# Two more layer 1 steps per tile as split fp32r matmuls, with VectorE's other work moved

### Which function is being tuned?

```python
e = stack of 39 embedding rows of 16 floats for each of 1024 samples     # (1024, 39, 16)
z0 = einsum('bid,bjd->bdij', x0, x0).reshape(B, D, F0 * F0)
cur0 = relu(einsum('bdk,kl->bld', z0, W0))          # W0: (39*39, 128)
next_h, direct0 = split(cur0, 2, axis=1)            # 64 maps each
z1 = einsum('bid,bjd->bdij', x0, next_h).reshape(B, D, F0 * 64)
cur1 = relu(einsum('bdk,kl->bld', z1, W1))          # W1: (39*64, 128)
z = sum(concatenate([direct0, cur1], axis=1), axis=-1)
y = relu(relu(concatenate([z, dense_ctx]) @ W_top1 + b_top1) @ W_top2 + b_top2) @ W_top3
```

### Which lines change?

Two steps of each of the 30 later tiles go from `F` to `W`; the last `0` and the middle `V` stand one slot later. The first two tiles keep one split step. Rings for the halves grow, the sums move to the slots at or just past the ends of tiles, the layout of the rows moves from events 24 and 36 of a block to 27 and 34, and the low halves by VectorE in layer 1 get a semaphore of their own (`low_w`). The accumulation's last matmul may now be a low half. In setup there are five instead of three pairs of weight chunks to split.

```diff
-TILE_EVENTS = "FVR0F0V0FHTVFFF"
-FIRST_EVENTS = "FFR0F0F0FKTWFFF"
+TILE_EVENTS = "FVR0F0WV0HTVFWF"
+FIRST_EVENTS = "FFR0F0FF0FKTFWF"
...
-NSPLIT = 8
-NLOW = 7
+NSPLIT = 10
+NLOW = 9
...
-DIRECT_PARTS, DIRECT_LAST = [(2, 4), (2, 6)], (3, 1)
-CUR_PARTS, CUR_LAST = [(3, 3), (3, 5)], (0, 2)
+DIRECT_PARTS, DIRECT_LAST = [(1, 14), (1, 15)], (2, 14)
+CUR_PARTS, CUR_LAST = [(3, 6), (3, 13)], (0, 6)
...
-LAY_OUT_AT = (24, 36)
+LAY_OUT_AT = (27, 34)
...
-               "native": "FHK", "rounds": SPLIT1, "low_v": "0RKW", "low_p": "HV"}
+               "native": "FHK", "rounds": SPLIT1, "low_v": "0R", "low_w": "KW", "low_p": "HV"}
...
+    def low_closes(tile):
+
+        return split_of[tile] + LAG1 > last["1", tile]
...
+            elif events[e][0] in "KW":
+                engine.wait_ge(low_w, through("low_w", e, i))
...
                 dve.tensor_tensor(zl[:, lo(e), :], products[:, prod(e), :], zh[:, half(e), :].bitcast(F32),
-                                  ALU.subtract).then_inc(low_v, 1)
+                                  ALU.subtract).then_inc(low_w, 1)
...
                     ins = pe.matmul(acc[tile % 2], w1[:, c + n, :], products[:, prod(e), n * COLS:(n + 1) * COLS],
-                                    start=(opens(e) and n == 0), stop=(closes(e) and n == chunks[-1]))
+                                    start=(opens(e) and n == 0),
+                                    stop=(closes(e) and n == chunks[-1] and not low_closes(tile)))
...
                     ins = pe.matmul(acc[tile % 2], w1h[:, split_chunks.index(c), n, :],
-                                    zl[:, lo(e), n * COLS:(n + 1) * COLS], start=False, stop=False)
+                                    zl[:, lo(e), n * COLS:(n + 1) * COLS], start=False,
+                                    stop=(low_closes(tile) and e == split_of[tile] and n == PAIR - 1))
```

More of the change, by code:

```diff
@@ L328, in build @@
         low_v = sem("low_v")
+        low_w = sem("low_w")
         low_p = sem("low_p")
@@ L590, in low_last @@
                 dve.tensor_tensor(zl[:, lo(e), 0:COLS], products[:, prod(e), COLS:WIDE],
-                                  zh[:, half(e), 0:COLS].bitcast(F32), ALU.subtract).then_inc(low_v, 1)
+                                  zh[:, half(e), 0:COLS].bitcast(F32), ALU.subtract).then_inc(low_w, 1)
             def sum_part(which, lo, n, b, i, ready, part):
```

### What does the profiler show before the change?

How to read it: one execution, slowest core, us unless ns; L and a number is a source line. 1 busy time by engine, 2 the same in 40 slices (tenths; PEclk the granted TensorE clock), 3 DMA queues, 4 the chain that set the end, 5 groups by cost and what they waited for, 6 DMA issues and landing times.

```text
span 826.1 us, 9889 instructions
## 1 busy us (share of the span) xinstructions
PE 758.6 (92%) x2730; PEld 476.3 (58%) x2730; DVE 623.4 (75%) x590; ACT 453.6 (55%) x631; POOL 551.2 (67%) x436
## 2 busy tenths in 40 slices
PE   1028999999999999999999999999999999999997
PEld 1015565666566666666666666666666666666664
DVE  4016779988789778987789779887789778897693
ACT  0025455666666655665665656665656556666541
POOL 6767727887677877778677886778667872333350
PEclk9558999999999999999999999999999999999999
DMA  7018999997998979897998979898897969899790
GB/s 201 6 44 229 240 246 239 235 248 182 258 246 233 239 195 256 217 248 190 243 268 215 243 180 263 221 243 219 214 280 211 247 180 247 223 239 243 187 258 17
DMA packets 70927, 177.43 MB, mean 215 GB/s; under 512 B 22542, under 2 KB 27918, under 8 KB 70775
## 3 DMA queue, kind: packets, MB, share of 16 engines
q1 hardware_dynamic: 60919, 174.57, 80.2%
q0 software_dynamic: 9984, 2.58, 3.2%
HBM read 174.43 MB, written 2.63 MB: 214 GB/s over the span
## 4 chain that ended last, share of the span: by engine, by line
PE 86%; POOL 4%; issue 4%; DVE 3%; ACT 2%; DMA 0%; ACTq 0%; DVEq 0%
PE psum L847 44%; PE psum L888 9%; PE psum L856 9%; PE psum L829 6%; PE psum L895 5%; PE psum L863 5%; POOL rows L470 4%; PE psum L822 2%; PE psum L803 2%; PE psum L811 2%; ACT psum L694 1%; PE psum L879 1%; PE psum L880 1%; DVE products L560 1%; PE psum L872 1%
## 5 line engine op out<-in xcount | busy, mean ns | idle before, releaser
L560 DVE TENSOR_TENSOR products<-products,psum 128x1024 f32<-128x1024 f32 x320 | 377.9, 1214 | 28.2 <-ACT psum L712 18.8
L847 PE MATMUL psum<-products,w 128*128 128x512 f32 x848 | 390.6, 594 | 2.4 <-DVE products L560 2.4
L470 POOL DMA_INDIRECT rows<-tbl_dram,ids_now x312 | 297.4, 953 | 85.6 <-issue 75.6
L479 POOL TENSOR_TENSOR zl<-products,zh 128x1024 fp32r<-128x1024 f32 x90 | 214.9, 2388 | 166.3 <-ACT zh L699 165.7
L847 PEld LDWEIGHTS psum<-products,w 128*128 128x128 f32 x848 | 160.7, 190 | 152.0 <-issue 130.8
L693 ACT ACTIVATE zh<-psum 128x1024 fp32r<-128x1024 f32 (+1 forms) x128 | 117.3, 917 | 97.5 <-PE psum L829 97.0
L699 ACT CAST zh<-products 128x1024 fp32r<-128x1024 f32 x92 | 96.0, 1043 | 87.3 <-DVE products L560 87.3
L568 DVE TENSOR_TENSOR zl<-psum,zh 128x1024 fp32r<-128x1024 f32 x96 | 116.8, 1217 | 21.6 <-ACT psum L694 21.6
L694 ACT ACTIVATE psum<-psum 128x1024 f32<-128x1024 f32 (+1 forms) x128 | 116.3, 908 | 0.8
L829 PE MATMUL psum<-xsel,sel 104*128 104x512 f32 (+1 forms) x224 | 112.5, 573 | 3.8 <-DVE xsel L550 1.9
L574 DVE TENSOR_TENSOR zh<-psum,zh 12x512 fp32r<-12x512 f32 x32 | 22.1, 689 | 91.2 <-ACT psum L694 91.1
(11 more groups left out here) (62 smaller groups left out, 597.5 us busy)
## 6 DMA issues: line engine op xcount, KB each, us to landing
products<-x_dram SPq DMA_DIRECT2D x320, 256.0 KB, 5.7
products<-x_dram SPq DMA_DIRECT2D x640, 128.0 KB, 6.0
rows<-tbl_dram,ids_now POOLq DMA_INDIRECT x312
x_dram<-xrows SPq DMA_DIRECT2D x32, 80.0 KB
w<-w_dram SPq DMA_DIRECT2D x1, 1280.0 KB, 10.9
top<-top_dram SPq DMA_DIRECT2D x2, 512.0 KB, 11.0
products<-w0a_dram SPq DMA_DIRECT2D x1, 448.0 KB, 3.1
products<-w0b_dram SPq DMA_DIRECT2D x1, 448.0 KB, 4.0
```

The source lines that it names most:

```text
L470: pool.indirect_dma_start(rows[:, f * DIM:(f + 1) * DIM], None, tables[f], bass.IndirectOffsetOnAxis(ap=ids_now[:, f:f + 1], axis=0)).then ...
L479: pool.tensor_tensor(zl[:, lo(e), :], products[:, prod(e), :], zh[:, half(e), :].bitcast(F32), ALU.subtract).then_inc(low_p, 1)
L560: dve.tensor_tensor(to, to, hid[:, tile % 2:tile % 2 + 1, :].to_broadcast([P, PAIR, COLS]), ALU.mult).then_inc(multiplied, 1)
L847: ins = pe.matmul(acc[tile % 2], w1[:, c + n, :], products[:, prod(e), n * COLS:(n + 1) * COLS], start=(opens(e) and n == 0), stop=(closes ...
```

### What were the times without the change?

| | before |
|---|---|
| median of 3 runs | 828.17 us |
| profiled execution, its own time | 827.92 us |
| its span | 826.1 us |
| TensorE (PE) busy | 758.6 us, 92% |
| VectorE (DVE) busy | 623.4 us, 75% |
| ScalarE (ACT) busy | 453.6 us, 55% |
| GpSimd (POOL) busy | 551.2 us, 67% |
| chain that ended last | PE 86%, POOL 4%, issue 4%, DVE 3%, ACT 2% |

### Did it help?

The kernel now needs 1.1% more time.

The changed kernel takes 838.01 us (median of 4 runs, 837.79 to 838.30) against 828.14 us for the kernel before: the ratio is 1.0113, with a 95% interval from 1.0101 to 1.0125. It is slower by about 10 us, where 811 us was predicted. One of the four runs of a kernel further down, the one with the sums and the layout put back, took 897 us at a lower clock and is left out of its median.

The account below looks back on a forecast made before the run. TensorE's own work, busy 99.41 of 100 us mid-kernel, was taken to set the time. 828.2 - 21 (split steps) + 6 (TensorE waiting) - 2 (layout) = 811 us, range 804 to 820.

Parts of the forecast that it names:

- The saving on TensorE: Layer 1 steps on TensorE: a split step takes 0.35 us less than an fp32 step; 60 steps save 21 us.
- That VectorE would still fit: VectorE in the middle stretch: with 60 added subtractions, 73 us in all, it goes from about 80% to about 91%.
- The mis-sized term: First W's subtraction waits for its rounding, delaying the second layer 0 low half: TensorE waits 0.2 us per tile, 6 us.
- Moving the sums and the layout of rows: Later layout slot shortens a short wait of the transpositions, a few us at most; some 2 us regained.
- DMA was forecast to fit: DMA in the middle stretch: busy 0.88 of the time, a 2.5% faster pace asks for about 0.90, which fits.
- The way to the other side that the prediction named: VectorE over 90% loses its lead; TensorE waits over 0.7 us per tile, giving 832 us; chance of slower 0.04.

### Why was the prediction wrong?

**The main cause.** The two subtractions per tile that the change gives to VectorE stand in its queue ahead of low halves that TensorE needs, and TensorE waits for these. With the two subtractions cut to 64 of 1,024 columns, and nothing else left out, the kernel took 814.2 us instead of 838.0 us. These 24 us are more than what the split steps save.

**The saving on TensorE was right by the row, and came out at two thirds.** It was put at 0.35 us for each of 60 steps, 21 us. In the changed kernel the matmuls of the split steps start 0.22 to 0.24 us apart, where 0.22 to 0.23 us had been read before. The kernel with the subtractions cut, with all matmuls of the change, had blocks of 92.0 us against 94.0 us before, where 91.2 us were reckoned, and was 14 us faster than the kernel before.

**That VectorE would still fit was wrong in the way it was argued.** Its share was forecast at about 91% (the prediction's own numbers come nearer to 92%) and came out at 86.8% from 300 to 400 us and at most 89.1% in the other middle stretches, because the whole slowed down. The forecast share was read as room. A mean share doesn't tell whether the work can be done when it is due. The same two subtractions per tile, added to the kernel before, where nobody uses them, made it 62 us slower near the slots of the change and 13 us slower near the end of the tile. The 62 us overstate those slots: there the kernel before also lays out rows once per block, which the change had moved ahead, and TensorE waited 3.9 us for that.

**The mis-sized term.** The prediction gave TensorE 0.2 us of waiting per tile, 6 us in all, because the first subtraction must wait for its rounding and the low half of the second layer 0 step stands behind it. This is the step that failed. The mechanism is the right one for a part, and its size was wrong: a block of four tiles is 4.0 us longer than TensorE's work allows for, 1.0 us per tile. In the whole, the saving of 21 us would leave 807 us, and 838 us were measured: 31 us, where the sum had 6 of waiting less 2 regained. This is the place in the changed kernel (timeline of VectorE; start us, us). L575 is the low half of layer 0, L589 the subtraction of a split step, L567 the multiplication of the products, L604 a sum:

```profile
338.77 1.22 DVE L575 TENSOR_TENSOR zl<-psum,zh 128x1024 fp32r<-128x1024 f32 x1
341.54 1.23 DVE L589 TENSOR_TENSOR zl<-products,zh 128x1024 fp32r<-128x1024 f32 x1 [1.55 <-ACT zh L706]
342.69 1.22 DVE L567 TENSOR_TENSOR products<-products,psum 128x1024 f32<-128x1024 f32 x1
343.82 1.22 DVE L575 TENSOR_TENSOR zl<-psum,zh 128x1024 fp32r<-128x1024 f32 x1
344.95 1.50 DVE L604 TENSOR_REDUCE maps<-maps 128x64 f32<-128x768 f32 x1
346.36 2.35 DVE L567 TENSOR_TENSOR products<-products,psum 128x1024 f32<-128x1024 f32 x2
348.62 1.23 DVE L575 TENSOR_TENSOR zl<-psum,zh 128x1024 fp32r<-128x1024 f32 x1
```

and what ScalarE (L700 and L701 square, L706 rounds) and TensorE (L829 transposes, L871 takes a low half of layer 0) do meanwhile:

```profile
338.62 1.02 ACT L700 ACTIVATE zh<-psum 128x1024 fp32r<-128x1024 f32 x1
339.53 1.02 ACT L701 ACTIVATE psum<-psum 128x1024 f32<-128x1024 f32 x1
340.47 1.98 ACT L706 CAST zh<-products 128x1024 fp32r<-128x1024 f32 x2
```

```profile
345.09 0.64 PE L829 MATMUL psum<-eye,rows_kept 128*80 128x128 f32 x4
...
349.90 0.73 PE L871 MATMUL psum<-zl,w0h 128*128 128x512 f32 x2 [1.02 <-DVE zl L575]
```

VectorE stands 1.55 us until ScalarE, busy with the squares, has rounded the first W; then come its subtraction, a multiplication and the low half that ends at about 345.0 us. The transposition starts at 345.09 us. VectorE does not catch up: a sum, two multiplications and the third low half follow, and TensorE stands 1.02 us for that one, after which the next tile's fills are late, and the squares and the rounding with them. From this transposition to the next one (368.34 us) 23.25 us pass; with both subtractions one slot later it was 21.5 us at the same place (341.66 to 363.20 us). The loss is not even: between transpositions the changed kernel takes 25.5, 23.8, 23.3 and 22.7 us in a block, with both later 25.3, 24.5, 21.5 and 21.6 us, so it falls on the two stretches without a top layer step. The prediction counted the wait for the bank once, as a small difference, and didn't follow the delay round to the next tile.

**What order is worth.** With both subtractions one slot later, behind the low half that the bank needs, the kernel took 823.9 us, although nothing is removed from VectorE; 14 of the 27 us between 838 us and the forecast come back. With the first one alone moved, two of six blocks came down by the same 2.2 us and the others not at all (837.1 us); in each of the others one subtraction of VectorE was held up by GpSimd's and took 3.4 us instead of 1.2 us. Another 10 us lie between both moved and both cut. They go with the subtractions' time; what part of it is holding up was not run apart. The kernel with both cut was 9 us above the 805 us that the prediction's sum gives without waiting (828 - 21 - 2); why stays open.

**Other reasons that were tried.** Moving the sums and the layout of rows was forecast to give 2 us; put back, the changed kernel took 845.4 us, so the moves give some 7 us and are no part of the loss. TensorE had waited 4.3 us for the layout from 200 to 700 us before the change and not at all after it, so the 2 us were too few. What of the 7 us belongs to the sums and what to the layout was not run apart. The second subtraction's rounding ahead of the relu was suspected too: with the relu first the kernel took 839.7 us, no gain. Moving the second subtraction alone gave 839.6 us. With one split step less per tile, the first of the two, it took 827.8 us, so of the 4.0 us per block 3.0 come from the first. DMA was forecast to fit, and no wait for it appears among TensorE's.

**The way to the other side that the prediction named**, VectorE above 90% losing its lead and more than 0.7 us of waiting per tile for products and low halves, is near to what happened, with 1.0 us per tile; but VectorE was below 90%, and hardly any of TensorE's waiting was for products. Slower had been given a chance of 0.04, and VectorE had not been followed through one tile: in the kernel before, VectorE waited 91.1 us for the squares of the short layer 0 step, 3 us per tile (31 times), which looked like room for 2.4 us. But this wait lies at the start of the layer 0 part of a tile, as that step comes first in it. The second subtraction stands ahead of it and could use it; the first stands behind it, before the low half that the transposition needs. In the stretch shown above, VectorE has 9.2 us from the low half of the short step at 335.79 us to 345.0 us, and 7.65 us of work and 1.55 us of waiting fill them.

### What carries over to other kernels?

Room on an engine is to be counted between two deadlines, not over a tile: before work is moved to an engine that is idle for 20% of the time, find the next result that the pacing engine waits for, and put the work behind it. A wait of the helper engine ahead of that stretch is no room in it. And where two engines hold one another's instructions up, a move by one slot can lose what it should gain by meeting the other engine: compare block by block.

### What did the runs show of the hardware?

VectorE's subtractions with both inputs in SBUF and GpSimd's subtractions ran one after the other, not side by side. In the changed kernel with the first of the two subtractions alone moved, VectorE's that began 0.04 us after GpSimd's took 3.43 us instead of 1.22 us; where the two began within 0.01 us, GpSimd's took 3.49 us instead of 2.38 us. The time held counts as busy. The kernel before shows the same in a copy of the layout, which reads one SBUF tensor: 2.59 us while GpSimd subtracts, once per block, where the same copy at its new place in the changed kernel takes 0.43 us:

```profile
293.62 2.59 DVE L545 COPY rows_kept<-rows 128x320 f32<-128x320 f32 x1
```

```profile
293.56 2.36 POOL L479 TENSOR_TENSOR zl<-products,zh 128x1024 fp32r<-128x1024 f32 x1
```

The multiplications of the products, with one input in PSUM, kept their 1.21 to 1.22 us in every trace (at most 1.23 us). The Trainium skill, SBUF — State Buffer, in "SBUF: two separate sides", says that VectorE and GpSimd share a port pair which is locked for a whole instruction, by VectorE when it has two SBUF inputs or a 2-port mode, and that the other blocks; these rows agree. That the copy runs in such a mode is not shown by a run here.

TensorE's clock: in the kernel before with load added in the W slots, TensorE stood 3.93 us until 338.57 us, and in the stretches around and after it the granted clock was below the upper of its two levels (2.4 GHz) for a part of the time; six fp32 matmuls took 3.66 us in place of 2.74 us. Busy time of PE, PEld, DVE, ACT, POOL, granted clock, DMA share, GB/s:

```profile
335.00:340.00 5.00, 1.43 (x7) 1.24 (x8) 4.94 (x6) 1.40 (x3) 2.74 (x3) 0.91 0.65 171
340.00:345.00 5.00, 5.00 (x15) 2.72 (x14) 4.94 (x5) 1.43 (x3) 2.50 (x2) 0.75 0.59 189
345.00:350.00 5.00, 5.00 (x27) 3.71 (x27) 5.00 (x6) 2.26 (x6) 3.85 (x4) 1.00 0.82 231
```

A second stand of 2.4 us per block, for the bank, came with a lower clock in some blocks (first row) and not in others (second row):

```profile
366.00:370.00 4.00, 3.29 (x10) 2.39 (x11) 4.00 (x4) 2.02 (x4) 2.71 (x3) 0.57 0.10 22
469.00:473.00 4.00, 3.47 (x13) 2.16 (x14) 4.00 (x4) 1.99 (x3) 2.54 (x3) 1.00 0.15 30
```

Blocks with two such falls took 102.8 to 103.0 us and those with one 101.6 to 101.8 us, so a fall costs about 1.2 us, and of the 7.6 to 9.0 us by which these blocks are longer than before 1.2 to 2.4 us are the clock's. In the changed kernel, with waits of at most 1.9 us, the granted clock of the middle stretches stays at 1.00. But short waits are no safety: with the load at the tile's end TensorE stood 1.6 to 1.8 us once per block, and one of the five times, at 455.61 us, the clock fell to 0.73 in the 5 us from 455 us; that block took 97.6 us instead of 95.9 to 96.0 us.
